# A recommendation tower on one core: zeroing shared out, a second one-hot buffer, the first table looked up whole, and the last tile's layers in two halves

## The chip, the cores and the metric

The kernel runs on 1 core of one Trainium2 chip. The metric is the device time of one execution in microseconds (us), the median of several runs. One profiled execution gives the rows that are read below; its times count from the start of its span.

## The reference, cut to what matters

512 samples, 26 embedding tables of 128 columns, float32 throughout.

```python
e = jnp.stack([tbl_0[ids[:, 0]], ..., tbl_25[ids[:, 25]]], axis=1)   # 512 x 26 x 128
combined = jnp.concatenate((dense[:, None, :], e), axis=1)           # 27 features
interactions = jnp.einsum('bfd,bgd->bfg', combined, combined)
z = concatenate((dense, interactions[:, iu, ju]), axis=1)            # upper triangle: 351 pairs
h = jnp.concatenate([z, dense], axis=1)                              # 607 columns
h = jnp.maximum(h @ W_top1 + b_top1, 0.0)                            # 607 x 512
h = jnp.maximum(h @ W_top2 + b_top2, 0.0)                            # 512 x 256
y = h @ W_top3                                                       # 256 x 1
```

Eight of the tables have 1,000 rows and are looked up on TensorE; the other 18 are gathered.

## The kernel before, in words

The 512 samples are four tiles of 128 (tile 3 is `LAST`). The order of the work is a list written by hand, `STEPS`; each engine walks it and does its own share of every step, in that order, with semaphores between the engines.

**The gathers.** GpSimd (POOL) issues 72 indirect DMAs, 18 features for each of the four tiles, in one row from the start (L383). TensorE (PE) transposes what has landed in groups of three or four features (step `group`, L622) into PSUM, and ScalarE (ACT) copies a group to `features_T` (L391). `GROUPS` lists the features of a group.

**The hot tables.** For each of the eight tables (step `hot`) PE spreads the ids over 125 partitions (L587), VectorE (DVE) compares them with the row numbers and so writes seven of the eight one-hot chunks of 125 x 512 (L505, two instructions of 2048 and 1536 columns), and ACT writes the eighth. The table is split in a high part (ACT, fp32r) and a low part (DVE, L515), and PE multiplies each of them with the one-hot chunks (L611, 16 matmuls of 512 columns). There is one `onehot` buffer, so DVE writes a chunk only once the lookup before has used it.

**The pairs.** Steps `pairs` and `spread`: PE multiplies the features of two samples at a time (L649; 58 columns of weights, 52 moving columns, in two column halves of the array), 16 matmuls in each of a tile's four parts. After two parts, half a tile, ACT and DVE copy the products to `pairs_T` with eight instructions each (L391 and L283). The pairs of features 12 and up are small; they go through DRAM and come back as `packed_T` (SP's queue, L357 and L363). For tile 3 there are two passes: `EARLY` (features 13 and up among themselves, L643), and `LATE` for the rest, once the last gathered features are there.

**The layers.** Layer 1 of a tile has five chunks: `"dense"`, 0, 1, 2 and `"packed"` (L686), four matmuls of 128 columns each; layer 2 has eight (L700), layer 3 two (L709). ACT and DVE apply the biases and the ReLU. A float32 matmul stands in the trace as two records, each with a weight load of its own (the PEld rows), a transpose and an fp32r matmul as one.

The tail of `STEPS`:

```python
STEPS += [("layer3", 1)] + group(3, 3) + [("layer2", 2)] + group(3, 4) + layer1(3, "dense")
STEPS += part(LATE, 0) + part(LATE, 1) + part(LATE, 2) + part(LATE, 3) + [("layer3", 2)]
STEPS += layer1(3, "packed", 0, 1, 2) + [("layer2", 3)] + [("layer3", 3)]
```

## Time and profile before

| | before |
|---|---|
| median of 3 runs | 116.73 us (115.96 to 116.82) |
| profiled execution | 116.79 us |
| its span, first to last instruction | 114.9 us |
| mean granted TensorE clock | 1.00 |
| busy share PE, weight loads, DVE, ACT, POOL | 86%, 70%, 61%, 66%, 61% |
| DMA | 12.46 MB, 108 GB/s |

The profiled execution stands for the median; 1.89 us of it lie outside the span. Busy shares are averages over stages with different limits, so the stages are read one by one.

### The profile page before, as it was taken

The numbers are of one execution on the slowest core, as the hardware profiler recorded it, in microseconds if no ns is written. First come the engines' busy times: TensorE is split into PE (matmuls) and PEld (weight loads), VectorE is DVE, ScalarE is ACT, GpSimd is POOL, SyncE is SP. The second block draws the span as 40 slices with busy tenths as digits, with TensorE's granted clock in tenths as the row PEclk, the third lists the DMA queues.
The fourth block names the chain that finished last, engine by engine and source line by source line (L and its number), as shares of the span: only waits on it lengthen the run. The fifth ranks groups of instructions, "written<-read, shape, count | busy, mean of one in ns | idle before, by whom it ended". The sixth has DMA issues, their size and how long they took to land.

```text
span 114.9 us, 3014 instructions
## 1 busy us (share of the span) xinstructions
PE 98.6 (86%) x1229; PEld 80.9 (70%) x1229; DVE 70.3 (61%) x133; ACT 75.3 (66%) x155; POOL 70.5 (61%) x79
## 2 busy tenths in 40 slices
PE   0268969899999899997987989899999897999892
PEld 0127747676868476775976968799999675988780
DVE  4779899989999999980454029607280054509121
ACT  7683069599999949796599029937288254829230
POOL 2777777677767776777777677677777760000000
PEclk9999999999999999999999999999999999999999
DMA  2899879998776221121122422233115211210000
GB/s 46 228 229 226 204 161 241 297 286 241 187 222 146 87 65 46 49 71 46 51 63 70 129 72 66 78 113 86 47 46 160 74 50 24 74 39 11 0 6 4
DMA packets 8700, 12.46 MB, mean 108 GB/s; under 512 B 2324, under 2 KB 5900, under 8 KB 8686
## 3 DMA queue, kind: packets, MB, share of 16 engines
q1 hardware_dynamic: 6382, 7.54, 24.6%
q0 software_dynamic: 2304, 4.72, 16.1%
q8 instruction: 10, 0.16, 0.6%
q14 instruction: 4, 0.03, 0.1%
HBM read 11.21 MB, written 1.05 MB: 107 GB/s over the span
## 4 chain that ended last, share of the span: by engine, by line
PE 41%; DVE 15%; issue 12%; ACT 11%; POOL 9%; DMA 7%; another core or an unknown queue 4%; ACTq 0%
PE mlp_ps L686 11%; POOL gathered L383 9%; DVE onehot L505 9%; PE dots_ps L649 8%; PE mlp_ps L611 7%; ACT pairs_T L391 5%; PE mlp_ps L700 5%; DMA gathered<-in_tbl_dram,ids_sb 5%; PE turn_ps L622 4%; ACT features_T L391 3%; PE dots_ps L643 3%; DVE pairs_T L283 3%; DVE table_lo L515 3%; DMA ids_sb<-in_ids_dram 2%
## 5 line engine op out<-in xcount | busy, mean ns | idle before, releaser
L383 POOL DMA_INDIRECT gathered<-in_tbl_dram,ids_sb x72 | 69.7, 967 | 23.3 <-issue 21.6
L283 DVE COPY pairs_T<-dots_ps 26x112 f32<-26x112 f32 (+4 forms) x80 | 19.6, 245 | 29.8 <-PE dots_ps L649 9.2
L505 DVE TENSOR_TENSOR onehot<-dots_ps,row_number 125x2048 fp32r<-125x2048 f32 (+1 forms) x16 | 31.6, 2015 | 1.9 <-PE dots_ps L587 1.4
L391 ACT ACTIVATE pairs_T<-dots_ps 26x112 f32<-26x112 f32 (+4 forms) x80 | 18.7, 234 | 17.5 <-PE dots_ps L649 5.4
L611 PE MATMUL mlp_ps<-onehot,table_hi 125*128 125x512 f32 x64 | 26.3, 432 | 2.5 <-DVE onehot L505 2.5
L611 PE MATMUL mlp_ps<-onehot,table_lo 125*128 125x512 f32 x64 | 24.7, 407 | 0.0
L391 ACT ACTIVATE features_T<-turn_ps 128x512 f32<-128x512 f32 (+1 forms) x21 | 20.7, 1029 | 1.1 <-PE turn_ps L622 1.1
L611 PEld LDWEIGHTS mlp_ps<-onehot,table_hi 125*128 125x128 f32 x64 | 12.9, 204 | 8.4 <-issue 5.4
L649 PE MATMUL dots_ps<-features_T 128*58 128x52 f32 x512 | 16.0, 217 | 1.4 <-issue 1.2
L649 PEld LDWEIGHTS dots_ps<-features_T 128*58 128x58 f32 x512 | 14.6, 133 | 2.9 <-issue 1.7
L611 PEld LDWEIGHTS mlp_ps<-onehot,table_lo 125*128 125x128 f32 x64 | 12.8, 200 | 2.6
L622 PE MATMUL turn_ps<-ident,gathered 128*128 128x128 f32 x72 | 11.4, 278 | 2.8 <-DMA gathered<-in_tbl_dram,ids_sb 2.4
L686 PE MATMUL mlp_ps<-pairs_T,w_pairs 128*128 128x128 f32 x96 | 12.2, 279 | 0.5 <-DVE pairs_T L283 0.4
L686 PEld LDWEIGHTS mlp_ps<-pairs_T,w_pairs 128*128 128x128 f32 x96 | 11.3, 192 | 0.9 <-ACT pairs_T L391 0.6
L622 PEld LDWEIGHTS turn_ps<-ident,gathered 128*128 128x128 f32 x72 | 8.3, 141 | 5.1 <-DMA gathered<-in_tbl_dram,ids_sb 3.9
L587 PE MATMUL dots_ps<-ids_rows,pick 26*125 26x512 f32 x16 | 6.7, 504 | 5.1 <-DVE ids_rows L540 5.1
L451 ACT ACTIVATE onehot<-dots_ps,minus_row 125x512 fp32r<-125x512 f32 x8 | 5.5, 686 | 8.2 <-PE mlp_ps L611 8.2
L515 DVE TENSOR_TENSOR table_lo<-table_sb,table_hi 125x512 fp32r<-125x512 f32 x16 | 10.2, 678 | 0.5 <-ACT table_hi L391 0.5
L391 ACT ACTIVATE table_hi<-table_sb 125x1024 fp32r<-125x1024 f32 x8 | 8.4, 1047 | 2.6 <-DMA table_sb<-in_tbl_dram 2.6
L391 ACT ACTIVATE features_T<-mlp_ps 128x512 f32<-128x512 f32 x8 | 8.9, 1108 | 0.9 <-PE mlp_ps L611 0.9
L520 DVE TENSOR_SCALAR h_T<-mlp_ps,cols_sb 128x128 f32<-128x128 f32 x12 | 3.8, 348 | 8.2 <-PE mlp_ps L686 5.3
L700 PE MATMUL mlp_ps<-h_T,w_sb 128*128 128x128 f32 x64 | 8.1, 279 | 0.3 <-ACT h_T L430 0.3
(38 smaller groups left out, 63.7 us busy)
## 6 DMA issues: line engine op xcount, KB each, us to landing
table_sb<-in_tbl_dram SPq DMA_DIRECT2D x8, 448.0 KB
gathered<-in_tbl_dram,ids_sb POOLq DMA_INDIRECT x72, 3.5
spread_dram<-pairs_T SPq DMA_DIRECT2D x4, 256.0 KB, 2.4
w_sb<-in_W_top_dram SPq DMA_DIRECT2D x1, 512.0 KB, 5.8
table_sb<-in_tbl_dram SPq DMA_DIRECT2D x8, 52.0 KB
...
```

Source lines behind the costliest of these rows:

```text
L283: last = copy(pairs_T[SLOTS * f0:SLOTS * f0 + rows, chunks.start:end, samples], src.rearrange("p b f -> p f b"))
L383: nc.gpsimd.indirect_dma_start(gathered[:, t, place[s], :], None, tables[s - 1], bass.IndirectOffsetOnAxis(ap=ids_sb[:, t, s - 1:s], axis= ...
L391: return nc.scalar.activation(dst, src, ACT.Copy)
L451: nc.scalar.activation(x, ids_ps(1, h), ACT.Abs, bias=minus_row[:, i:i + 1]).then_inc(s_distance, 1)
L505: nc.vector.tensor_tensor(onehot[:, chunks.start:chunks.stop, :], ids_ps(0, h).unsqueeze(1).to_broadcast(shape), row[:, chunks.start:chunk ...
L515: nc.vector.tensor_tensor(table_lo[:, h % SPLIT_BUFS, chunks, :], table_sb[:, h % TABLE_BUFS, chunks, :], table_hi[:, h % SPLIT_BUFS, chun ...
L587: last = nc.tensor.matmul(ids_ps(e, h), pick[:, s:s + 1].to_broadcast([NT, HP]), ids_rows[:, :], start=True, stop=True)
L611: last = nc.tensor.matmul(mlp_ps[:, h % 2, :], part[:, h % SPLIT_BUFS, c, :], onehot[:, c, :], start=(c == 0 and first), stop=(c == n - 1 ...
L622: last = nc.tensor.transpose(turn_ps[:, k % 2, i, :], gathered[:, t, place[s], :], ident[:, :])
L649: last = nc.tensor.matmul(dots_view(p, half)[2 * SLOTS * g:2 * SLOTS * g + rows, place, :, 0:COLS], x.rearrange("p w s -> p (w s)")[:, 1:1 ...
L686: last = nc.tensor.matmul(h1_sum(c), w[:, c * P:(c + 1) * P], x[:, tile_cols(t)], start=first and c % 2 == 0, stop=final, skip_group_check ...
L700: last = nc.tensor.matmul(h2_sum(m), w2_sb[:, c, m * P:(m + 1) * P], h1_T[:, c, t % 2, :], start=(c == 0), stop=(c == C1 - 1))
```

## The change

1. **Zeroing shared out.** DVE zeroed `pairs_T`, `w1_pairs` and `w1_packed`. Now DVE zeroes chunks 0 to 4 of `pairs_T` and `w1_pairs` (ahead of the first one-hot instead of behind the first `low_part`), and ACT chunks 5 and 6 of `pairs_T` and `w1_packed`. ACT no longer zeroes the two late groups of the last tile.
2. **Two sets of one-hot chunks** (`ONEHOT_BUFS = 2`). In exchange `gathered` holds three tiles instead of four; the gathers of tile 3 wait until tile 0's groups are turned.
3. **First table looked up whole** (`WHOLE = 1`). Its eight chunks are multiplied as float32 straight from `table_sb`, with no split on ACT and DVE.
4. **The last tile's layers in two halves** of 64 samples: layers 1 to 3 are issued twice with 64 moving columns, the second half with its sums in the free banks of `dots_ps`.
5. **The last group split**, (1, 3) and (5, 7); the `LATE` pairs take 12 columns of a sample instead of 26.
6. `STEPS` is written in another order.

```diff
 GROUPS = [(14, 17, 1), (21, 24, 1), (10, 12, 1), (4, 8, 2), (1, 7, 2)]
+LAST_GROUPS = GROUPS[:-1] + [(1, 3, 2), (5, 7, 2)]
-TABLE_BUFS, SPLIT_BUFS = 3, 2
+TABLE_BUFS, SPLIT_BUFS, ONEHOT_BUFS = 3, 2, 2
+GATHERED_BUFS = 3
+ZERO_BY_ACT = 5
...
-        STEPS += group(1, 3) + part(0, 0) + part(0, 1) + group(1, 4) + layer1(0, "dense") + part(0, 2)
-        STEPS += part(0, 3) + group(2, 0) + group(2, 1) + layer1(0, 2, 1, 0) + part(1, 0) + part(1, 1)
-        STEPS += part(1, 2) + layer1(0, "packed") + part(1, 3) + group(2, 2) + [("layer2", 0)] + group(2, 3)
-        STEPS += group(2, 4) + layer1(1, 0, 2) + part(2, 0) + part(2, 1) + layer1(1, 1, "dense") + part(2, 2)
...
+        STEPS += group(1, 3) + group(1, 4) + part(0, 0) + part(0, 1) + layer1(0, "dense") + part(0, 2)
+        STEPS += part(0, 3) + part(1, 0) + group(2, 0) + group(2, 1) + layer1(0, 1, 0) + part(1, 1) + part(1, 2)
+        STEPS += layer1(0, 2, "packed") + part(1, 3) + group(2, 2) + [("layer2", 0)] + group(2, 3)
+        STEPS += layer1(1, 0, 2) + group(2, 4) + part(2, 0) + part(2, 1) + part(2, 2)
...
+        STEPS += group(3, 3) + [("layer2", 2)] + group(3, 4) + group(3, 5) + [("layer3", 2)] + part(LATE, 0)
+        STEPS += part(LATE, 1) + part(LATE, 2) + part(LATE, 3) + layer1_half(0, "dense", 0, 1, 2)
+        STEPS += layer1_half(1, "dense", "packed", 0) + layer1_half(0, "packed") + layer1_half(1, 1, 2)
+        STEPS += [("layer2", 3, 0)] + [("layer2", 3, 1)] + [("layer3", 3, 0)] + [("layer3", 3, 1)]
...
+        def samples_of(t, *half):
+            return slice(half[0] * P // 2, (half[0] + 1) * P // 2) if half else slice(0, P)
...
+        def sum_bank(i, t, *half):
+            return dots_ps[:, i, BANK:2 * BANK] if half == (1,) else mlp_ps[:, i, :]
...
+                    if t >= GATHERED_BUFS:
+                        old = t - GATHERED_BUFS
+                        pool.wait_ge(s_turned, turn("group", old, min(g, len(groups_of[old]) - 1)) + 1)
...
+            zero(pairs_T[:, ZERO_BY_ACT:CHUNKS, :]).then_inc(s_pairs_zeroed, 1)
+            zero(w1_packed[:, :].unsqueeze(1)).then_inc(s_w1_zeroed, 1)
...
-                    if h:
-                        dve.wait_ge(s_onehot_used, chunks_before[h - 1] + min(chunks[-1] + 1, hot_chunks[h - 1]))
+                    if h >= ONEHOT_BUFS:
+                        old = h - ONEHOT_BUFS
+                        dve.wait_ge(s_onehot_used, chunks_before[old] + min(chunks[-1] + 1, hot_chunks[old]))
...
+                    if h < WHOLE:
+                        last = nc.tensor.matmul(mlp_ps[:, h % 2, :], table_sb[:, h % TABLE_BUFS, c, :], x.bitcast(F32),
+                                                start=c == 0, stop=c == n - 1)
...
-                        rows = SLOTS + NF - 1
+                        rows, cols = SLOTS + NF - 1, PACK if p == LATE else COLS
```

On PE, from the last transposes of tile 3 to the end of the program, before (a number behind x counts matmuls; L649 are the `LATE` pairs, L686, L700 and L709 layers 1, 2 and 3):

```order
L622 MATMUL turn_ps<-ident,gathered 128x128 x4
L686 MATMUL mlp_ps<-dense_T,w_dense 128x128 x4
L649 MATMUL dots_ps<-features_T 58x2x26 x64
L709 MATMUL turn_ps<-h_T,cols_sb 1x128 x2
L686 MATMUL mlp_ps<-packed_T,w_packed 128x128 x4
L686 MATMUL mlp_ps<-pairs_T,w_pairs 128x128 x12
L700 MATMUL mlp_ps<-h_T,w_sb 128x128 x8
L709 MATMUL turn_ps<-h_T,cols_sb 1x128 x2
```

The same place on PE in the changed kernel (L689 are the `LATE` pairs, L726, L740 and L750 the layers):

```order
L662 MATMUL turn_ps<-ident,gathered 128x128 x4
L750 MATMUL turn_ps<-h_T,cols_sb 1x128 x2
L689 MATMUL dots_ps<-features_T 58x2x12 x64
L726 MATMUL mlp_ps<-dense_T,w_dense 128x64 x4
L726 MATMUL mlp_ps<-pairs_T,w_pairs 128x64 x12
L726 MATMUL dots_ps<-dense_T,w_dense 128x64 x4
L726 MATMUL dots_ps<-packed_T,w_packed 128x64 x4
L726 MATMUL dots_ps<-pairs_T,w_pairs 128x64 x4
L726 MATMUL mlp_ps<-packed_T,w_packed 128x64 x4
L726 MATMUL dots_ps<-pairs_T,w_pairs 128x64 x8
L740 MATMUL mlp_ps<-h_T,w_sb 128x64 x8
L740 MATMUL dots_ps<-h_T,w_sb 128x64 x8
```

Behind the `LATE` pairs stood 16 matmuls of layer 1 and 8 of layer 2, of 128 columns; now 40 and 16 stand there, of 64 columns, since the dense chunk too has moved behind the pairs. Layer 3 of tile 2 has moved ahead of them.

On PE around the groups (2, 0) and (2, 1), which are the eight transposes of one row, before:

```order
L622 MATMUL turn_ps<-ident,gathered 128x128 x3
L649 MATMUL dots_ps<-features_T 58x2x26 x32
L622 MATMUL turn_ps<-ident,gathered 128x128 x4
L686 MATMUL mlp_ps<-dense_T,w_dense 128x128 x4
L649 MATMUL dots_ps<-features_T 58x2x26 x32
L622 MATMUL turn_ps<-ident,gathered 128x128 x8
L686 MATMUL mlp_ps<-pairs_T,w_pairs 128x128 x12
```

and in the changed kernel:

```order
L662 MATMUL turn_ps<-ident,gathered 128x128 x7
L689 MATMUL dots_ps<-features_T 58x2x26 x32
L726 MATMUL mlp_ps<-dense_T,w_dense 128x128 x4
L689 MATMUL dots_ps<-features_T 58x2x26 x48
L662 MATMUL turn_ps<-ident,gathered 128x128 x8
L726 MATMUL mlp_ps<-pairs_T,w_pairs 128x128 x8
```

The first 16 pairs matmuls of tile 1 (`part(1, 0)`) have moved ahead of the two groups.

## Rows read from the trace of the kernel before

**Rows 1.** Busy time by stage: us, then PE, PEld, DVE, ACT, POOL, clock, DMA, GB/s

```profile
8.94:31.39 22.45, 21.24 (x84) 15.83 (x85) 21.15 (x19) 15.48 (x19) 17.26 (x18) 1.00 0.90 233
31.39:52.95 21.56, 20.32 (x92) 15.29 (x91) 19.74 (x16) 18.24 (x22) 16.38 (x18) 1.00 0.35 96
52.95:73.91 20.96, 17.98 (x333) 15.93 (x332) 9.51 (x35) 14.29 (x42) 15.78 (x18) 1.00 0.25 69
73.91:101.29 27.38, 25.68 (x534) 23.22 (x534) 9.65 (x38) 15.98 (x47) 15.61 (x17) 1.00 0.28 78
101.29:113.35 12.06, 10.90 (x184) 9.50 (x184) 4.30 (x19) 4.79 (x21) 0.00 (x0) 1.00 0.03 8
```

**Rows 2.** Timeline of PE in the tail: start us, length, line, shapes, records

```profile
101.29 3.62 PE L649 MATMUL dots_ps<-features_T 128*58 128x52 f32 x128 [0.18 <-ACT features_T L391]
104.84 0.60 PE L709 MATMUL turn_ps<-h_T,cols_sb 128*1 128x128 f32 x4
105.37 1.16 PE L686 MATMUL mlp_ps<-packed_T,w_packed 124*128 124x128 f32 x8
106.96 2.92 PE L686 MATMUL mlp_ps<-pairs_T,w_pairs 128*128 128x128 f32 x24 [0.43 <-DVE pairs_T L283]
110.14 2.05 PE L700 MATMUL mlp_ps<-h_T,w_sb 128*128 128x128 f32 x16 [0.27 <-ACT h_T L430]
```

**Rows 3.** Timeline of ACT and DVE around the tail

```profile
100.19 1.05 ACT L391 ACTIVATE features_T<-turn_ps 128x512 f32<-128x512 f32 x1 [0.28 <-PE turn_ps L622]
...
103.25 3.56 DVE L283 COPY pairs_T<-dots_ps 26x48 f32<-26x48 f32 x16 [3.15 <-PE dots_ps L649]
```

**Rows 4.** Weight loads: three from the timeline, then durations (ns, min/median/max) by line

```profile
106.93 0.19 PEld L686 LDWEIGHTS mlp_ps<-pairs_T,w_pairs 128*128 128x128 f32 x1 [0.59 <-ACT pairs_T L391]
107.04 0.19 PEld L686 LDWEIGHTS mlp_ps<-pairs_T,w_pairs 128*128 128x128 f32 x1
112.12 0.09 PEld L709 LDWEIGHTS turn_ps<-h_T,cols_sb 128*1 128x1 f32 x2
...
L700 PEld LDWEIGHTS mlp_ps<-h_T,w_sb x64: 186/192/192, 71.1 to 111.8; 128*128 128x128 f32 x64
L649 PEld LDWEIGHTS dots_ps<-features_T x512: 127/133/134, 54.0 to 104.7; 128*58 128x58 f32 x171
L709 PEld LDWEIGHTS turn_ps<-h_T,cols_sb x16: 79/82/83, 83.2 to 112.6; 128*1 128x1 f32 x16
```

**Rows 5.** PE at the first lookup, and a later lookup in the chain

```profile
8.94 3.75 PE L611 MATMUL mlp_ps<-onehot,table_hi 125*128 125x512 f32 x8 [1.31 <-DVE onehot L505]
12.49 2.89 PE L611 MATMUL mlp_ps<-onehot,table_lo 125*128 125x512 f32 x8
...
49.02 3.90 PE mlp_ps L611 x16
```

**Rows 6.** Timeline of DVE and ACT: the first zeroing, and two one-hots in turn

```profile
1.56 3.04 DVE L530 MEMSET pairs_T<- 128x3584 f32 x1 [1.56 <-PEq L744]
36.46 3.95 DVE L505 TENSOR_TENSOR onehot<-dots_ps,row_number 125x2048 fp32r<-125x2048 f32 x2
41.52 3.95 DVE L505 TENSOR_TENSOR onehot<-dots_ps,row_number 125x2048 fp32r<-125x2048 f32 x2
...
2.03 2.79 ACT L396 ACTIVATE features_T<-ident 128x2560 f32<-128x2560 f32 x1
```

**Rows 7.** Gathers: three issues on POOL, and PE's wait for group (2, 1)

```profile
13.42 1.73 POOL L383 DMA_INDIRECT gathered<-in_tbl_dram,ids_sb  x1 [0.30 <-issue]
58.50 0.94 POOL L383 DMA_INDIRECT gathered<-in_tbl_dram,ids_sb  x1 [0.30 <-issue]
93.45 0.94 POOL L383 DMA_INDIRECT gathered<-in_tbl_dram,ids_sb  x1 [0.30 <-issue]
...
61.05 0.66 PE L622 MATMUL turn_ps<-ident,gathered 128*128 128x128 f32 x4 [1.15 <-DMA gathered<-in_tbl_dram,ids_sb]
```

**Rows 8.** Tile 0's pairs to DRAM, and the layer that needs them back

```profile
61.66 0.40 SPq L357 DMA_DIRECT2D spread_dram<-pairs_T  x1
...
68.51 1.16 PE L686 MATMUL mlp_ps<-packed_T,w_packed 124*128 124x128 f32 x8
```

More of the change, by code:

```diff
@@ L182, in dlrm_tower @@
         s_out = sem("s_out")
-        N_PADS = 1 + NG - EARLY_GROUPS
         def group(t, g):
@@ L202, in layer1, with layer1_half @@
             return [("layer1", t, q) for q in chunks]
+        def layer1_half(half, *chunks):
+            return [("layer1", LAST, q, half) for q in chunks]
         STEPS = [("rows",)] + [("hot", 0)] + group(0, 0) + group(0, 1) + [("hot", 1)] + group(0, 2)
-        STEPS += [("dense",)] + [("hot", 2)] + group(0, 3) + [("hot", 3)] + group(0, 4) + [("hot", 4)]
-        STEPS += [("hot", 5)] + group(1, 0) + [("hot", 6)] + group(1, 1) + group(1, 2) + [("hot", 7)]
-        STEPS += group(1, 3) + part(0, 0) + part(0, 1) + group(1, 4) + layer1(0, "dense") + part(0, 2)
@@ L213, in dlrm_tower @@
-        STEPS += layer1(2, 2) + part(EARLY, 1) + part(EARLY, 2) + layer1(2, "packed") + part(EARLY, 3)
-        STEPS += [("layer3", 1)] + group(3, 3) + [("layer2", 2)] + group(3, 4) + layer1(3, "dense")
-        STEPS += part(LATE, 0) + part(LATE, 1) + part(LATE, 2) + part(LATE, 3) + [("layer3", 2)]
-        STEPS += layer1(3, "packed", 0, 1, 2) + [("layer2", 3)] + [("layer3", 3)]
-        chunks_of = [[step[2] for step in STEPS if step[:2] == ("layer1", t)] for t in range(TILES)]
-        assert all(sorted(map(str, x)) == sorted(map(str, [*range(WIDE), "dense", "packed"])) for x in chunks_of)
+        STEPS += [("hot", 2)] + group(0, 3) + [("hot", 3)] + group(0, 4) + [("hot", 4)] + [("dense",)]
@@ new lines, in dlrm_tower @@
+        STEPS += layer1(1, "packed", 1, "dense") + part(2, 3) + [("layer3", 0)] + [("layer2", 1)] + group(3, 0)
+        STEPS += layer1(2, "dense", 2) + group(3, 1) + group(3, 2) + layer1(2, 0, 1) + part(EARLY, 0)
+        STEPS += part(EARLY, 1) + part(EARLY, 2) + layer1(2, "packed") + part(EARLY, 3) + [("layer3", 1)]
+        STEPS += group(3, 3) + [("layer2", 2)] + group(3, 4) + group(3, 5) + [("layer3", 2)] + part(LATE, 0)
+        STEPS += part(LATE, 1) + part(LATE, 2) + part(LATE, 3) + layer1_half(0, "dense", 0, 1, 2)
@@ new lines, in dlrm_tower @@
+        STEPS += layer1_half(1, "dense", "packed", 0) + layer1_half(0, "packed") + layer1_half(1, 1, 2)
+        STEPS += [("layer2", 3, 0)] + [("layer2", 3, 1)] + [("layer3", 3, 0)] + [("layer3", 3, 1)]
+        PARTS_OF = [(t,) for t in range(LAST)] + [(LAST, 0), (LAST, 1)]
+        chunks_of = {part: [step[2] for step in STEPS if step[0] == "layer1" and (step[1], *step[3:]) == part]
+                     for part in PARTS_OF}
+        assert all(sorted(map(str, x)) == sorted(map(str, [*range(WIDE), "dense", "packed"])) for x in chunks_of.values())
@@ L248, in dots_view @@
         def dots_view(p, half):
-            return dots_ps[:, (2 * p + half) % 2, :].rearrange("p (b w s) -> p b w s", w=2, s=SLOTS)
+            slots = SLOTS // 2 if p == LATE else SLOTS
+            x = dots_ps[:, (2 * p + half) % 2, 0:PER_QUAD * slots]
+            return x.rearrange("p (b w s) -> p b w s", w=2, s=slots)
         def early_view(half):
@@ L671, in layer1 @@
                 if first_wide:
-                    wait_spread(pe, moved_halves(LATE if t == LAST else t))
+                    wait_spread(pe, moved_halves(LATE, *half) if t == LAST else moved_halves(t))
                 if q == "packed":
@@ L685, in layer1 @@
                         w, x = w1_pairs[:, q, :], pairs_T[:, q, :]
-                    last = nc.tensor.matmul(h1_sum(c), w[:, c * P:(c + 1) * P], x[:, tile_cols(t)],
+                    last = nc.tensor.matmul(h1_sum(c, t, *half), w[:, c * P:(c + 1) * P], x[:, columns(t, *half)],
                                             start=first and c % 2 == 0, stop=final, skip_group_check=True)
```

228 lines of the change are left out of this document (121 added, 107 removed).

## The prediction

> **What bounds the kernel now.** I first read the busy time by stage [rows 1]. Up to 31.39 us and again up to 52.95 (the hot tables) PE and DVE are both close to full. DVE sets the pace there: its one-hots start 5.06 us apart [rows 6], while the sixteen matmuls of a lookup need 3.90 us [rows 5]. From 52.95 on PE is the busiest engine, 17.98 of 20.96 us and 25.68 of 27.38. In the tail, from 101.29, PE is busy 10.90 of 12.06 us and everything behind the last gathered features stands in a line: pairs, copies, layer 1, 2, 3 [rows 2].
>
> Beside this runs a clock of its own, the gathers. POOL issues one every 1.25 us. The forty-fourth starts at 58.50, ends at 59.44 and has landed at 61.05, where PE has waited 1.15 us for it [rows 7]: 1.61 us from its end to its landing. The seventy-second and last starts at 93.45, so it is there at 93.45 + 0.94 + 1.61 = 96.0 us. Nothing that PE or DVE save in the hot phase moves these two times, and the waiting PE at 61.05 takes away nearly all that is saved ahead of it.
>
> So I cut the span in two: the head, up to the start of the `LATE` pairs (101.29 us, I call it T0), and the tail, the 12.06 us from there to 113.35.
>
> **The head, part by part.** *Zeroing.* DVE's first memset falls from 3584 to 2560 columns: 3.04 x 2560/3584 = 2.17 us [rows 6], so the first lookup can start up to 0.87 us earlier. ACT gets 1024 + 512 columns more, at 2.79/2560 us each 1.7 us, and loses its first table split; it then still waits for the second table. The second memset of DVE falls into its wait for the spread ids. Cost nothing; were the cover gone, at most 1.7 us at the start.
>
> *First table whole.* At the first lookup the granted clock reads 1.00, yet eight matmuls of 512 columns take 12.49 - 8.94 = 3.55 us, 0.44 each, and a later lookup takes 3.90/16 = 0.24 each [rows 5]: that is TensorE's lower level of 1.2 GHz and then the upper one of 2.4. Before this PE had done little. Whole, a chunk costs two float32 records, each as long as two of these: 8 x 2 x 0.87 = 14 us if all ran at the lower level, 7.7 at the upper. With a start at 8.1 and the rise near 14.2, as now, it is about seven records at 0.87 and nine at 0.45: an end near 18.1 us, 2.9 later than now (12.49 + 2.89 - 0.17). Against it, DVE has the second one-hot ready long before, and with two buffers PE no longer waits for DVE in the later lookups, and its steps shrink from 5.06 us to some 4.85 (3.90 of matmuls, the rest spread ids and transposes), so seven of them give back about 1.5 us, and the pauses between the first lookups about 1 us more. The hot phase ends within 1 us of now.
>
> *Gathers.* What then stands at group (2, 1) is the same landing. The one long issue, 1.73 us at 13.42, against 0.94 otherwise [rows 7], lies beside a DVE memset and subtractions which the change takes away or moves: between 0 and 0.8 us earlier for every later gather. The Trainium skill (SBUF — State Buffer, section "SBUF: two separate sides") says that a VectorE float32 copy in a fast mode locks GpSimd out of writing descriptors; by it the whole 0.8 us would come back, and the trace agrees as far as this one issue goes. The new wait of POOL on `s_turned` is for tile 0's groups, turned some 40 us before.
>
> *Order.* PE has 16 pairs matmuls done before the wait at 61.05 (a quarter of 3.55 us: 0.89), and the dense chunk of tile 3 goes from before T0 to behind it (8 records, 0.9). That is 1.8 us less work between 61.05 and T0. Against it: layer 3 of tile 2 now stands ahead of T0 (0.53 us, half hidden by the last copy), and layer 1 of tile 0 needs the packed pairs: from SP's issue at 61.66 to their use at 68.51 are 6.85 us [rows 8]. The pairs of tile 0 can now be copied some 1 us earlier, so the packed chunk comes at about 67.5, and PE waits there; a group copy of 1.05 us [rows 3] that had layer 1 of tile 1 as its cover now stands bare. The split of the last group makes the last copy some 0.59 instead of 1.05 us. I put T0 1.0 us earlier, at 100.3; the ends are 101.8 (the hot phase ends 1 us late and nothing comes back) and 96.9 (the last landing at 96.0, two transposes and a short copy, with all work before it done).
>
> **The tail.** Here I choose by the weight loads. Each record of a float32 matmul has one. Two loads of 128 columns with nothing but each other to wait for start at 106.93 and 107.04, 0.11 us apart; two of one column start within 0.01 us (both lie in 0.09 us, where one lasts 0.08) [rows 4]. Durations say the same: 82 ns for one column, 133 for 58, 192 for 128, so 0.87 ns a column and 0.11 us for 128. The stream of layer 1 runs at (2.92 - 0.39)/23 = 0.11 us a record [rows 2]. With 128 moving columns the streaming takes about as long: layer 3's four records, with one weight column and 128 moving ones, need 105.37 - 104.84 = 0.53 us, 0.13 each [rows 2]. So the rows of before don't show which of the two holds a record. With 64 moving columns the streaming halves and the load doesn't: the 128 weight columns are the same. So a matmul of half a tile costs what one of a whole tile costs, and the last tile's layers cost twice.
>
> The Trainium skill (TensorE: Matmul & The Clock Gate, section "LDWEIGHTS (loading the stationary operand)") says that a load takes its columns divided by 1.2 in ns, whatever the rows, 107 ns for 128; the 0.11 us here agree.
>
> From T0, in `STEPS` order: the `LATE` pairs 3.55 us as before (to 104.84), since the load of 58 columns stays and only the moving columns fall from 52 to 24; two loads share the array's halves, 0.05 each, and the pair of records takes 2 x 0.028. The first half's copies start at T0 + 1.96 and the two halves take 3.56 as now [rows 3], so they are done at T0 + 5.5, under the dense and first-half chunks. Then 40 matmuls, 80 records x 0.111 = 8.9 us of layer 1, with no wait in them. Layer 2 has 32 records, 3.55 us, and all its ReLUs but the last lie under PE's other half. From its last record on it goes as now: 3.21 us from 110.14 to the end, less 16 x 0.111, is 1.43. The sum is 3.55 + 8.9 + 3.55 + 1.43 = 17.4, with 0.1 for changes between operands 17.5 us, against 12.06: **5.4 us more**.
>
> Head and tail: 116.79 - 1.0 + 5.4 = **121.2 us**. The profiled execution and the median (116.73) differ by less than this sum can tell.
>
> **The rivals.** *Streaming holds the layers (faster).* If weight loads run faster than the rows suggest when the streaming lets them, 64 columns cost 0.056 us a record, and the `LATE` pairs shrink to about 2.1 us. Then copies bound the first half: first half at T0 + 2.9, second at T0 + 4.7, layer 1 ends near T0 + 7.4, layer 2 adds 1.8 and the end 1.4: 10.6 us, 1.4 less than now. With the head 116.79 - 1.0 - 1.4 = 114.4. It decides from a load below about 0.06 us. For it speaks that loads and streaming overlap; against it the 0.11 us between two loads that wait for nothing else, and the durations by columns. The Trainium skill (same page, section "Back-to-back issue gap") lists about 60 cycles for 1 to 64 moving columns against 134 for 128, taken by themselves; by that table the halves would be cheap, as in this rival.
>
> *The head runs into the last gather.* If PE's waits go as well, T0 is 96.9 and the end 101.29 - 96.9 = 4.4 us earlier: 116.79 - 4.4 + 5.4 = 117.8. Against it speaks PE's work, 25.68 of 27.38 us in the last stage of the head; it would need every wait between 52.95 and T0 (3.0 + 1.7 us) to go.
>
> *The head slips.* If the first table runs at the lower level to its end (14 us) and the packed wait adds to it, T0 is 101.8: 122.7, with 0.5 for a slower stream of records 123.2.
>
> *The halves do nothing.* If the copies hid more of the first half than I count, nothing changes: PE has no wait there, so its record count alone sets the tail.
>
> **How the numbers follow.** My forecast has 0.62, the streaming rival 0.14, the gather rival 0.12, the slipped head 0.12. The range goes from 117.8 to 123.2: it takes in the last three cases with their bounds, nearly 0.86, and leaves out the streaming one. About 1% (1.2 us) is what a measurement of this kernel can tell from no change: faster is the streaming rival, 0.14; within 1% is half of the gather rival, 0.06; slower the rest, 0.80.
>
> **What would show it.** In the changed trace, records of layers 1 and 2 with 64 columns about 0.11 us apart (0.056 in the rival); `LATE` pairs in 3.5 us (2.1); T0 near 100.3; the last gather issued at 92.6 to 93.5; the first lookup's end near 18 us; DVE's one-hots no longer 5.06 us apart without a pause; PE waiting for the packed pairs of tile 0 near 67 us. I am wrong if the half-tile records come closer than 0.08 us, or if T0 comes before 98.5.

## The result and the profile after

The changed kernel takes **123.15 us** (median of 4 runs: 122.85, 122.89, 123.41, 125.4), the kernel before 116.78 beside it (115.96 to 117.53). The ratio is 1.054, 95% interval 1.0445 to 1.0632: slower by 5.4%. The forecast of 121.2 was 1.95 us too low; the measured time lies 0.05 us inside the end of its range (117.8 to 123.2). The profiled execution took 122.85 us with a span of 121.0, 6.06 us more than the 116.79 of before. Some runs of a kernel are over 1.5% slower than its fastest, most of them with a mean granted clock under 1.0; a median counts them and a ratio leaves them out.

The busy time by stage of the changed kernel, with the columns of [rows 1]; the third line ends where the hot phase ends, the fifth at T0:

```profile
7.90:24.00 16.10, 14.54 (x44) 7.97 (x44) 12.21 (x10) 9.59 (x12) 12.75 (x12) 1.00 0.72 173
24.00:31.00 7.00, 7.00 (x25) 5.12 (x26) 4.80 (x4) 2.86 (x5) 5.17 (x7) 0.76 1.06 265
31.00:54.50 23.50, 23.50 (x107) 18.02 (x108) 21.12 (x18) 19.44 (x24) 18.01 (x19) 1.00 0.50 119
54.50:74.90 20.40, 17.53 (x334) 16.04 (x332) 9.51 (x35) 14.52 (x42) 15.52 (x17) 1.00 0.27 72
74.90:102.30 27.40, 24.97 (x530) 22.33 (x530) 9.65 (x38) 15.71 (x48) 16.11 (x18) 1.00 0.29 79
102.30:119.40 17.10, 16.90 (x249) 16.47 (x248) 4.86 (x22) 5.56 (x25) 0.00 (x0) 1.00 0.02 6
```

The last line is the tail, 17.10 us against 12.06: **5.04 us more**, with PE busy 16.90 of them. T0 stands at 102.30 against 101.29: **1.01 us later**, where I had put it 1.0 earlier. Beside [rows 1] the hot phase ends 1.55 us late (54.50, 52.95); the next stage takes 20.40 instead of 20.96 and gives 0.56 back; the one up to T0 takes 27.40 instead of 27.38 and gives nothing.

The timeline of PE in the tail, beside [rows 2]:

```profile
102.30 3.60 PE L689 MATMUL dots_ps<-features_T 128*58 128x24 f32 x128
105.83 1.11 PE L726 MATMUL mlp_ps<-dense_T,w_dense 128*128 128x64 f32 x8
106.77 2.84 PE L726 MATMUL mlp_ps<-pairs_T,w_pairs 128*128 128x64 f32 x24
109.45 1.06 PE L726 MATMUL dots_ps<-dense_T,w_dense 128*128 128x64 f32 x8
...
114.81 1.95 PE L740 MATMUL mlp_ps<-h_T,w_sb 128*128 128x64 f32 x16
118.48 0.72 PE L750 MATMUL turn_ps<-h_T,cols_sb 128*1 128x64 f32 x8
...
118.54 0.39 PE L750 MATMUL turn_ps<-h_T,cols_sb 128*1 128x64 f32 x4
118.59 0.39 PE L750 MATMUL turn_ps<-h_T,cols_sb 128*1 128x64 f32 x4
```

Read the starts. Eight records of layer 1 with 64 moving columns take 110.35 - 109.45 = 0.90 us (the next group starts at 110.35), twenty-four take 109.45 - 106.77 = 2.68: 0.112 each, as with 128. The 80 of layer 1 take 114.81 - 105.83 = 8.98 us, the 32 of layer 2 3.67. The `LATE` pairs take 3.53 us, though their moving columns went from 52 to 24. No wait stands in any of these rows. The last two rows look into layer 3, whose records have 64 moving columns too, but one weight column: they start at 118.48, 118.54 and 118.59, 0.055 us apart.

In the head, PE at the first lookup, at its first long wait, and in the third lookup ([rows 5] before), as the timeline has them:

```profile
7.92 9.06 PE L645 MATMUL mlp_ps<-onehot,table_sb 125*128 125x512 f32 x16
16.82 1.04 PE L662 MATMUL turn_ps<-ident,gathered 128*128 128x128 f32 x8
23.93 0.55 PE L662 MATMUL turn_ps<-ident,gathered 128*128 128x128 f32 x3 [1.56 <-DMA gathered<-in_tbl_dram,ids_sb]
27.00 0.63 PE L652 MATMUL mlp_ps<-onehot,table_lo 125*128 125x512 f32 x1
27.43 0.63 PE L648 MATMUL mlp_ps<-onehot,table_hi 125*128 125x512 f32 x1
29.75 0.39 PE L652 MATMUL mlp_ps<-onehot,table_lo 125*128 125x512 f32 x1
29.98 0.39 PE L648 MATMUL mlp_ps<-onehot,table_hi 125*128 125x512 f32 x1
```

After the wait of 1.56 us for group (0, 2) the granted clock of the stage reads 0.76 (the second line of the table by stage). From 25.72 to 28.71 the records stand 0.43 us apart instead of 0.23, the distance of TensorE's lower level of 1.2 GHz: seven records at 0.2 us more each, 1.4 us. In this execution the pause costs about twice its length. Not every pause does: PE waits 1.87 us at 16.82 in experiment 12 and 2.74 us at 50.95 in experiment 10, and the records behind stay 0.23 us apart. Nor is the fall of the clock shown to be what makes the kernel slow: the one of its runs whose clock stayed at 1.0 took 123.41 us, the two at 0.986 took 122.85 and 122.89.

Why the group is late: POOL's issues and DVE's subtractions, and the table loads that SP issues after them (the issue of 1.73 us in [rows 7] is the counterpart):

```profile
13.40 3.13 POOL L421 DMA_INDIRECT gathered<-in_tbl_dram,ids_sb  x1 [0.30 <-issue]
...
13.23 2.47 DVE L547 TENSOR_TENSOR table_lo<-table_sb,table_hi 125x512 fp32r<-125x512 f32 x4
...
17.02 0.31 SPq L354 DMA_DIRECT2D table_sb<-in_tbl_dram  x1
```

DVE now makes the second table's and the third table's low parts in a row, four subtractions from 13.23 to 15.70. The POOL issue that starts at 13.40 ends at 16.53, 0.8 us after them. Every later gather is 1.4 to 1.8 us later than before: the last is issued at 95.25, before at 93.45 [rows 7]. And no table buffer comes free before the first lookup's end, so the transfers of three tables and the weights are all issued between 17.02 and 21.21 us, beside group (0, 2); before, their first was issued at 11.68.

The two causes can be told apart by the eleventh issue, the last of group (0, 2): in the changed kernel, and before with PE's first use of the group:

```profile
18.09 0.94 POOL L421 DMA_INDIRECT gathered<-in_tbl_dram,ids_sb  x1 [0.31 <-issue]
...
16.71 0.94 POOL L383 DMA_INDIRECT gathered<-in_tbl_dram,ids_sb  x1 [0.30 <-issue]
22.15 0.55 PE L622 MATMUL turn_ps<-ident,gathered 128*128 128x128 f32 x3 [0.30 <-DMA gathered<-in_tbl_dram,ids_sb]
```

It ends at 19.03 instead of 17.65, 1.38 us later, and the group lands 4.90 us after that instead of 4.50. So of the 1.78 us (23.93 less 22.15) 1.4 are the long issue and 0.4 the slower landing beside the table loads.

How the lateness reaches T0, at group (2, 1) and at the packed pairs of tile 0:

```profile
63.04 0.40 SPq L392 DMA_DIRECT2D spread_dram<-pairs_T  x1
63.43 0.66 PE L662 MATMUL turn_ps<-ident,gathered 128*128 128x128 f32 x4 [1.30 <-DMA gathered<-in_tbl_dram,ids_sb]
69.48 1.16 PE L726 MATMUL mlp_ps<-packed_T,w_packed 124*128 124x128 f32 x8 [0.48 <-DMA packed_T<-spread_dram]
```

PE waits 1.30 us for group (2, 1), which lands 2.38 us later than before (61.05 [rows 7]). With this alone PE would reach the packed chunk at 69.00. But the pairs of tile 0 start behind the hot phase, 1.77 us later than before (55.85, 54.08), and their packed part is not back until 69.48. The packed chunk stands 0.97 us later than before (68.51 [rows 8]), and T0 1.01 later.

### The profile page after: what moved, and what is told of

Same layout as the page of the kernel before. It is cut to its first block, busy times and chain, and to the rows that moved or that the text cites. A ratio compares the mean times of both kernels' runs of the same rounds, so it can differ in the third digit from the quotient of the medians.

```text
span 121.0 us, 3138 instructions
## 1 busy us (share of the span) xinstructions
PE 106.9 (88%) x1289; PEld 87.0 (72%) x1289; DVE 68.4 (57%) x134; ACT 74.2 (61%) x159; POOL 72.1 (60%) x79
## 3 DMA queue, kind: packets, MB, share of 16 engines
HBM read 11.21 MB, written 1.05 MB: 101 GB/s over the span
## 4 chain that ended last, share of the span: by engine, by line
PE 66%; DMA 10%; POOL 10%; issue 5%; ACT 4%; DVE 2%; SPq 2%
PE mlp_ps L726 14%; PE mlp_ps L648 11%; PE dots_ps L689 10%; POOL gathered L421 10%; PE mlp_ps L652 10%; DMA gathered<-in_tbl_dram,ids_sb 5%; PE turn_ps L662 5%; PE mlp_ps L740 5%; PE dots_ps L726 4%; PE dots_ps L683 3%; PE dots_ps L621 3%; ACT features_T L429 2%; DMA spread_dram<-pairs_T 2%; PE turn_ps L750 2%; DMA ids_sb<-in_ids_dram 2%
## 5 line engine op out<-in xcount | busy, mean ns | idle before, releaser
L537 DVE TENSOR_TENSOR onehot<-dots_ps,row_number 125x2048 fp32r<-125x2048 f32 (+3 forms) x17 | 31.5, 1901 | 3.3 <-issue 3.3
L648 PE MATMUL mlp_ps<-onehot,table_hi 125*128 125x512 f32 x56 | 23.6, 421 | 0.0
L652 PE MATMUL mlp_ps<-onehot,table_lo 125*128 125x512 f32 x56 | 22.8, 408 | 0.0
L429 ACT ACTIVATE features_T<-turn_ps 128x512 f32<-128x512 f32 (+2 forms) x22 | 20.5, 979 | 3.8 <-PE turn_ps L662 3.6
L689 PE MATMUL dots_ps<-features_T 128*58 128x52 f32 (+1 forms) x512 | 15.3, 216 | 1.5 <-ACT features_T L429 1.1
L689 PEld LDWEIGHTS dots_ps<-features_T 128*58 128x58 f32 x512 | 14.4, 133 | 2.7 <-ACT features_T L429 1.6
L648 PEld LDWEIGHTS mlp_ps<-onehot,table_hi 125*128 125x128 f32 x56 | 11.1, 198 | 4.4 <-issue 1.8
L726 PE MATMUL mlp_ps<-pairs_T,w_pairs 128*128 128x128 f32 (+1 forms) x96 | 12.0, 277 | 0.7 <-ACT h_T L469 0.7
L726 PEld LDWEIGHTS mlp_ps<-pairs_T,w_pairs 128*128 128x128 f32 x96 | 11.3, 192 | 1.0 <-issue 0.9
L552 DVE TENSOR_SCALAR h_T<-mlp_ps,cols_sb 128x128 f32<-128x128 f32 (+1 forms) x12 | 3.6, 331 | 10.4 <-PE mlp_ps L726 7.8
L645 PE MATMUL mlp_ps<-onehot,table_sb 125*128 125x512 f32 x16 | 9.1, 731 | 0.0
L740 PE MATMUL mlp_ps<-h_T,w_sb 128*128 128x128 f32 (+1 forms) x64 | 7.9, 277 | 0.0
```

The source lines that it names most:

```text
L429: return nc.scalar.activation(dst, src, ACT.Copy)
L537: nc.vector.tensor_tensor(onehot[:, h % ONEHOT_BUFS, chunks.start:chunks.stop, :], ids_ps(0, h).unsqueeze(1).to_broadcast(shape), row[:, c ...
L645: last = nc.tensor.matmul(mlp_ps[:, h % 2, :], table_sb[:, h % TABLE_BUFS, c, :], x.bitcast(F32), start=c == 0, stop=c == n - 1)
L648: nc.tensor.matmul(mlp_ps[:, h % 2, :], table_hi[:, h % SPLIT_BUFS, c, :], x, start=c == 0, stop=False)
L652: last = nc.tensor.matmul(mlp_ps[:, h % 2, :], table_lo[:, h % SPLIT_BUFS, c, :], x, start=False, stop=c == n - 1)
L689: last = nc.tensor.matmul(dots_view(p, half)[2 * SLOTS * g:2 * SLOTS * g + rows, place, :, 0:cols], x.rearrange("p w s -> p (w s)")[:, 1:1 ...
```

## The experiments

Each ratio is to runs of the kernel before made beside the experiment; their median was 117.67 us (first to fourth), 116.95 (fifth to eighth), 116.25 (ninth to eleventh), 116.04 (twelfth).

**1. The last tile in one piece.** The changed kernel, with its end as one tile:

```diff
-        STEPS += part(LATE, 1) + part(LATE, 2) + part(LATE, 3) + layer1_half(0, "dense", 0, 1, 2)
-        STEPS += layer1_half(1, "dense", "packed", 0) + layer1_half(0, "packed") + layer1_half(1, 1, 2)
-        STEPS += [("layer2", 3, 0)] + [("layer2", 3, 1)] + [("layer3", 3, 0)] + [("layer3", 3, 1)]
+        STEPS += part(LATE, 1) + part(LATE, 2) + part(LATE, 3) + layer1(3, "dense", "packed", 0, 1, 2)
+        STEPS += [("layer2", 3)] + [("layer3", 3)]
```

> The changed kernel with one part undone: the last tile's layers in one piece of 128 samples, dense and packed chunks first, then chunks 0, 1, 2. Weight-load theory (a record costs its load of 128 columns, 0.11 us, however few columns stream): layers 1 and 2 fall from 112 to 56 records, the tail from 17.1 back to about 12.1 us, 117.8 us in all. Rival (the tail is longer because the dense chunk and the layers now stand behind the pairs, not because of the halves): the tail stays at 15 us or more, 121 to 123 us.

119.02 us (117.53 to 120.81), ratio 1.013 [0.991, 1.035]: 1.2 us above my number, and 4.1 us under the changed kernel. Its profile has this tail, from its first row to its last:

```profile
103.78 3.60 PE L688 MATMUL dots_ps<-features_T 128*58 128x24 f32 x128
...
114.59 0.90 PE L749 MATMUL turn_ps<-h_T,cols_sb 128*1 128x128 f32 x4
```

From 103.78 to the end of layer 3 at 115.49 are 11.7 us, against 118.48 + 0.72 - 102.30 = 16.9 with the halves: 5.2 us. The dense chunk stands behind the pairs in both, so this is the price of the halves alone. The head was not better here: T0 at 103.78. Its issues on POOL took 0.94 us each, but PE waited elsewhere:

```profile
46.92 1.06 ACT L428 ACTIVATE table_hi<-table_sb 125x1024 fp32r<-125x1024 f32 x1 [3.15 <-DMA table_sb<-in_tbl_dram]
51.65 0.77 PE L647 MATMUL mlp_ps<-onehot,table_hi 125*128 125x512 f32 x1 [3.01 <-DVE onehot L536]
```

The last hot table landed at 46.92, so DVE's last subtractions, the one-hot behind them and the last lookup came late; the granted clock of the records behind (51.65 to 53.00) is 0.50.

**2. The halves alone.** The kernel before with the last tile in two halves and the `LATE` pairs at 24 moving columns (`slots` halved). With the changed order of this tail the dense chunk moves from ahead of the `LATE` pairs to behind them (the first pair of lines):

```diff
-        STEPS += [("layer3", 1)] + group(3, 3) + [("layer2", 2)] + group(3, 4) + layer1(3, "dense")
+        STEPS += [("layer3", 1)] + group(3, 3) + [("layer2", 2)] + group(3, 4)
...
-        STEPS += layer1(3, "packed", 0, 1, 2) + [("layer2", 3)] + [("layer3", 3)]
+        STEPS += layer1_half(0, "dense", 0, 1, 2)
+        STEPS += layer1_half(1, "dense", "packed", 0) + layer1_half(0, "packed") + layer1_half(1, 1, 2)
+        STEPS += [("layer2", 3, 0)] + [("layer2", 3, 1)] + [("layer3", 3, 0)] + [("layer3", 3, 1)]
```

> The kernel before with one part of the change alone: the last tile's layers in two halves, with the LATE pairs at 12 columns, in the changed kernel's order from the LATE pairs on. Weight-load theory: the tail grows from 12.1 to about 17.1 us, 121.8 us in all. Rival (the loss is an interplay with the rest of the change, such as the later gathers): 118 us or less.

122.17 us (121.17 to 122.3, clock 1.0 in all), ratio 1.045 [1.030, 1.060]. T0 stays where it was (101.20; a wait of 1.11 us for the group's copy stands where the dense chunk stood), and the eight records of 64 columns take 0.89 us (108.88 to 109.77):

```profile
101.20 3.60 PE L674 MATMUL dots_ps<-features_T 128*58 128x24 f32 x128 [1.11 <-ACT features_T L414]
108.88 1.06 PE L711 MATMUL dots_ps<-dense_T,w_dense 128*128 128x64 f32 x8
109.77 1.06 PE L711 MATMUL dots_ps<-packed_T,w_packed 124*128 124x64 f32 x8
```

This one part, with the dense chunk that moved with it, carries 4.5 of the loss of 6.4 us by the medians and 5.5 by the spans.

**3. Quarter-size halves.** The changed kernel with 16 of the 64 samples in each half; the other 96 samples of the last tile are left out (their outputs are zeros, which POOL writes at the start):

```diff
-            return slice(half[0] * P // 2, (half[0] + 1) * P // 2) if half else slice(0, P)
+            return slice(half[0] * P // 2, half[0] * P // 2 + P // 8) if half else slice(0, P)
```

> The changed kernel, in which the layers of the last tile take only the first 16 of each half's 64 samples; the outputs of the other 96 samples of that tile are left out. The records are as many, with 16 moving columns instead of 64, and the same 128 weight columns. Weight-load theory: the records stay 0.11 us apart and the tail 17 us, 122.7 us in all (ReLUs are shorter, 0.2 us). Rival (the streaming holds a record): a quarter of the columns takes at least 4 us off the tail, under 119 us.

134.14 us (130.54 to 135.67, mean clock 0.901 to 0.919 in the four runs). Two stages of its tail, then PE's rows:

```profile
108.32:109.24 0.92, 0.92 (x13) 0.92 (x9) 0.85 (x5) 0.86 (x5) 0.00 (x0) 1.00 0.00 0
109.24:114.31 5.07, 5.07 (x26) 5.07 (x26) 0.99 (x5) 0.89 (x5) 0.00 (x0) 0.51 0.00 0
```

```profile
108.32 1.06 PE L727 MATMUL mlp_ps<-dense_T,w_dense 128*128 128x16 f32 x8
114.31 1.87 PE L727 MATMUL dots_ps<-dense_T,w_dense 128*128 128x16 f32 x8
116.02 1.87 PE L727 MATMUL dots_ps<-packed_T,w_packed 124*128 124x16 f32 x8
...
131.47 0.61 PE L751 MATMUL turn_ps<-h_T,cols_sb 128*1 128x16 f32 x8
```

The first eight records, at a clock of 1.00, take 0.92 us: 0.115 each, with an eighth of the moving columns of a whole tile. Streaming doesn't hold them. A fixed price of every record doesn't either: layer 3's records with one weight column come 0.055 us apart (118.48 to 118.59 above). What is left is the load of 128 columns. Then my number of 122.7 failed on something that I had not thought of: the granted clock falls to 0.51, the lower level, and stays there, and the records stand (116.02 - 114.31)/8 = 0.214 us apart. The weight load of 128 columns costs 0.11 us at the upper level and twice that at the lower one, which is the same conclusion from the other side: at the lower level too (0.50 from 131.47 on) the eight records of layer 3, with 16 moving columns and one weight column, take 0.61 us in all. The Trainium skill (TensorE: Matmul & The Clock Gate, section "LDWEIGHTS (loading the stationary operand)") gives 107 ns for 128 columns; the records of 16 and of 64 columns agree at the upper level, and those at the lower level take twice as long.

**4. The subtractions apart.** The changed kernel, DVE's second low part ahead of the second one-hot, so that only two subtractions stand in a row:

```diff
                     if a[0] + 1 == WHOLE:
-                        one_hot(a[0] + 1)
                         low_part(a[0] + 1)
+                        one_hot(a[0] + 1)
```

> The changed kernel with low_part(1) put back ahead of one_hot(1) on DVE, so that two and two of the four subtractions stand apart instead of four in a row. Lock theory (the gather issue of 3.13 us at 13.40 lasts as long as DVE's subtractions beside it): the longest issue falls below 2.2 us, group (2, 1) comes about 1.2 us earlier than 63.4, PE's wait for group (0, 2) shrinks and with it the stretch at the lower clock; about 121.5 us. Rival (the gathers are late for the table loads' traffic): the issue stays over 3 us and the time at 122.9.

121.94 and 121.64 us in the two runs at clock 1.0, where the changed kernel took 123.41; 124.92 and 127.06 in the two others, at 0.986 and 0.973. The median of 123.43 is no better than the changed kernel's. No issue on POOL takes over 1.11 us there, the last starts at 93.19, and the waits for groups (0, 2) and (2, 1) are gone. T0 is 101.39: 0.9 us of the head came back, not 2. The rows say what PE waits for now:

```profile
62.29 2.02 PE L726 MATMUL mlp_ps<-pairs_T,w_pairs 128*128 128x128 f32 x16 [0.55 <-DVE pairs_T L299]
68.56 1.16 PE L726 MATMUL mlp_ps<-packed_T,w_packed 124*128 124x128 f32 x8 [1.32 <-DMA packed_T<-spread_dram]
77.58 2.77 PE L689 MATMUL dots_ps<-features_T 128*58 128x52 f32 x96 [1.11 <-ACT features_T L429]
```

The packed pairs come back too late for a layer that now asks for them sooner (in the changed kernel 6.4 us from SP's issue at 63.04 to their use at 69.48, as in [rows 8]), and the group copy stands bare with 1.11 us, as it does in the changed kernel. Both were named in the prediction. The pairs of tile 0 start 0.84 us earlier than in the changed kernel (55.01), the packed chunk stands 0.92 earlier (68.56) and T0 0.91: with the gathers on time it is the packed pairs that PE waits for there.

**5 to 8. Is it the table buffers?** My theory was that the whole first table holds its buffer until 16.8 us and delays the later loads. Four kernels: the first table split as before (`WHOLE = 0`, fifth), the same with the last tile in one piece (sixth), a fourth table buffer (seventh), and the kernel before with only the zeroing and the two sets of one-hots changed (eighth; old order, split first table, whole last tile).

```diff
-WHOLE = 1
+WHOLE = 0
```

```diff
-TABLE_BUFS, SPLIT_BUFS, ONEHOT_BUFS = 3, 2, 2
+TABLE_BUFS, SPLIT_BUFS, ONEHOT_BUFS = 4, 2, 2
```

```diff
-TABLE_BUFS, SPLIT_BUFS = 3, 2
+TABLE_BUFS, SPLIT_BUFS, ONEHOT_BUFS = 3, 2, 2
+ZERO_BY_ACT = 5
```

> The changed kernel with the first table split again in a high and a low part, on ACT and DVE, as before; everything else as changed, the halves too. Buffer theory (the whole table holds its table_sb buffer to the end of the first lookup, 17.0 us, so that SP loads table 3 and all behind it 5 us later; DMA idles from 12 to 17 us, and then the loads crowd the gathers): table 3 is loaded before 12 us again, group (0, 2) has landed by 22.2, the wait at 22 to 24 us and the stretch at the lower clock are gone, the pairs start near T0 = 100.3 instead of 102.3, 120.9 us in all. Rival (the whole table costs nothing, the gathers are late for DVE's four subtractions alone): still 122.9 us.

> The changed kernel with the first table split again and the last tile's layers in one piece; zeroing, two one-hot sets, the split last group and the new order stay. Both theories of mine together: 122.9 - 2.0 - 5.0 = 115.9 us, 1 us faster than the kernel before. If the two losses are not additive (the gather wait returns): 117 us or more.

> The changed kernel with four table buffers instead of three, nothing else: the first table is still looked up whole, but table 3 need not wait for its buffer. Buffer theory: SP issues table 3 at about 6 us, no DMA pause at 12 to 17 us, group (0, 2) on time, 121.2 us. Rival (the whole lookup itself, 9.1 us instead of 6.3, makes the head late): the buffer changes nothing, 122.9 us.

> The kernel before with only the zeroing shared out and the two sets of one-hot chunks (gathered in three buffers, the LATE pairs at 12 columns); steps, groups, layers and the split of the first table as before. DVE no longer sets the pace of the lookups, but the gathers set the next stage: within 1 us of the kernel before, 116.2 us. If the order of the changed kernel is what lets the freed time through, this one is slower than the previous run by 0.5 to 1 us.

Fifth: 125.36 us, ratio 1.073 [1.067, 1.079]. Sixth: 120.44, 1.030 [1.024, 1.037]. Seventh: 124.15, 1.058 [1.047, 1.068]. Eighth: 121.46, 1.035 [1.025, 1.045]. The theory fell: without the whole first table the kernel is slower still, and a fourth buffer gains nothing. All four show a new, longer pause of PE: 5.75, 6.18 and 5.98 us at 20.8 us in the fifth, sixth and eighth, and 2.46 us at 30.56 in the profiled run of the seventh, its slowest. In the sixth:

```profile
9.45 3.22 POOL L420 DMA_INDIRECT gathered<-in_tbl_dram,ids_sb  x1 [0.31 <-issue]
...
20.83 1.12 PE L661 MATMUL turn_ps<-ident,gathered 128*128 128x128 f32 x4 [6.18 <-DMA gathered<-in_tbl_dram,ids_sb]
```

```profile
15.00:20.80 5.80, 0.00 (x0) 0.00 (x0) 1.91 (x3) 1.93 (x3) 4.28 (x6) 0.87 1.05 266
20.80:27.00 6.20, 6.17 (x17) 4.41 (x18) 3.82 (x2) 2.47 (x3) 4.68 (x6) 0.57 0.67 165
```

PE does nothing from 15.0 to 20.8 us while the DMA engines are full (1.05, 266 GB/s), and then works with a granted clock of 0.57. The eighth has it too (5.98 us at 20.79) with an issue on POOL of 1.87 us, so the pause doesn't hang on the long issue alone. Two things follow. Fifth less sixth is 4.92 us: the halves again. And the sixth, which has the new order and the split last group, is 1.0 us faster than the eighth, which has the old ones; the intervals of their ratios overlap, so this difference is not shown.

**9 and 11. Loads held for the gathers.** If the pause comes from table loads that compete with the gathers, SP should wait for group (0, 1) ahead of table 3 and for group (0, 2) ahead of table 4. Added to the sixth kernel (ninth) and to the kernel before (eleventh):

```diff
+                if h in (3, 4):
+                    sp.wait_ge(s_gathered[0][h - 2], 16 * len(group_slots[0][h - 2]))
                 sp.dma_start(table_sb[0:MOST, h % TABLE_BUFS, 0:n, :], rows[0:MOST]).then_inc(s_table[h], 16)
```

> The run with the first table split and the layers whole (120.4 us), with one more wait: SP loads table 3 only when group (0, 1) has landed, and table 4 and what follows only when group (0, 2) has. Traffic theory (tables 3 and 4 and two weight blocks, issued at 10.7 to 13.5 us, keep the DMA engines full and the gather of group (0, 1) waits behind them until 20.8 us; PE idles 6.2 us and its granted clock falls for the next 6 us): group (0, 1) lands by 16 us, no stretch at the lower clock, 115.5 us or less. Rival (the long issues on POOL beside DVE's subtractions make the group late): group (0, 1) stays at 20 us, 120 us in all.

> The kernel before with the same two waits on SP and nothing else. There table 3 is issued at 11.7 and group (0, 1) lands at 16.7 us, with PE idle 0.9 us. Traffic theory: group (0, 1) lands a little earlier, the executions in which the clock falls (118 to 121 us) become rarer, and the median is 116 us. If the held loads make the later tables late instead, PE waits for them and the time is 117.5 us or more.

Ninth: 119.19 us, ratio 1.023 [1.019, 1.027]. Eleventh: 117.66, 1.012 [1.008, 1.016], slower than the kernel before. In the ninth:

```profile
16.79 0.85 PE L663 MATMUL turn_ps<-ident,gathered 128*128 128x128 f32 x4 [1.84 <-DMA gathered<-in_tbl_dram,ids_sb]
53.59 0.47 PE L651 MATMUL mlp_ps<-onehot,table_hi 125*128 125x512 f32 x1 [2.87 <-DVE onehot L539]
```

The group is there at 16.79 instead of 20.83 with the same long issue on POOL (3.18 us): the competition on the DMA engines was 4 us of its lateness. But of these 4 us only about 1 shows in the time (ratio 1.023 against 1.030). The intervals of the two ratios overlap, so even this is not clear of noise. The granted clock still reads 0.68 and 0.75 in the same two stretches of its profiled execution (121.29 us, the slowest of six; the mean clock of the other five is 0.971). And PE waits 2.87 us ahead of the last lookup; since it waits 3.01 us there in experiment 1, with no load held, the holding is not shown to cause this. My number, at most 115.5, missed by 3.7.

**10. What is left without the halves and the long issue.** The first and the fourth edit together:

```diff
-                        one_hot(a[0] + 1)
                         low_part(a[0] + 1)
+                        one_hot(a[0] + 1)
...
-        STEPS += [("layer2", 3, 0)] + [("layer2", 3, 1)] + [("layer3", 3, 0)] + [("layer3", 3, 1)]
+        STEPS += [("layer2", 3)] + [("layer3", 3)]
```

> The changed kernel with the layers whole and the subtractions apart (two edits that were each tried alone), the first table still looked up whole. Runs whose clock never fell stood at 117.5 and 121.8 us for one edit each, the halves cost 5.0, so 116.7 us if the edits add, with little of the time at the lower clock. If the pause of PE ahead of a late table returns as with the layers whole alone: 118 us or more.

118.45 us (116.47 to 121.05, 12 runs), ratio 1.011 [1.006, 1.016]. I had expected 116.7 if the two edits add and 118 or more if the late table returns. It returned: PE waits 2.74 us at 50.95 for the last table's one-hot and 1.45 us at 69.72 for the packed pairs.

**12. The order alone.** The sixth kernel with the zeroing, the one set of one-hots and its comparisons put back, so that the new order and the split last group remain (with three buffers for `gathered` and the `LATE` pairs at 24 moving columns):

```diff
-TABLE_BUFS, SPLIT_BUFS, ONEHOT_BUFS = 3, 2, 2
+TABLE_BUFS, SPLIT_BUFS, ONEHOT_BUFS = 3, 2, 1
-    compares = [[range(0, n // 2), range(n // 2, n - 1)] for n in hot_chunks]
+    compares = [[range(c, min(c + 4, n - 1)) for c in range(0, n - 1, 4)] for n in hot_chunks]
```

> The kernel before with two parts of the change alone, the new order of the steps and the last group in two pieces (with the third set of gathered features reused and the late pairs at 24 moving columns, which come with them); zeroing, one set of one-hots with its three comparisons, the split first table and the last tile in one piece are as before. If the order itself is worth something and the lost time came in with the first stage (zeroing and the two sets of one-hots), PE does not wait over 2 us for groups (0, 1) or (0, 2), the granted clock stays up to 30 us, and T0 comes at about 100.3 us (the group 2 of tile 3's layer work and the short last copy): 115.5 us, ratio 0.985 to 0.995. That is also what the earlier pair of kernels says, in which the new order took 1.0 us off the old one with the first stage changed (120.44 against 121.46). If the order only shifts work from one wait to another, the bare group copy of about 1.1 us and the wait for the packed pairs take it back: 116.2 to 117.3, ratio within 0.5% of 1.

116.37 us against 116.04, ratio 1.0005 [0.996, 1.005]: no difference.

```profile
62.15 0.66 PE L658 MATMUL turn_ps<-ident,gathered 128*128 128x128 f32 x4 [1.93 <-DMA gathered<-in_tbl_dram,ids_sb]
100.70 3.60 PE L685 MATMUL dots_ps<-features_T 128*58 128x24 f32 x128
104.23 1.16 PE L722 MATMUL mlp_ps<-dense_T,w_dense 128*128 128x128 f32 x8
```

T0 is 100.70 and the dense chunk of 1.0 us (104.23 to 105.23) stands behind it, yet from T0 to the end of layer 3 are 11.7 us, as before (101.29 to 113.02), where layer 3 of tile 2 and a wait stood in its place. The 0.6 us of T0 are in the span (114.3 against 114.9), but the runs of the kernel before beside this one have spans from 113.7 to 115.2: they are not shown to be a gain. PE reaches group (2, 1) at 60.22, before at 59.90, and waits longer there because the group lands 1.10 us later (62.15); why it does is not shown. The 1.6 us from 100.70 to the changed kernel's 102.30 came in, by these two profiles, with the first stage: the zeroing, the two sets of one-hots and the whole first table.

## Why the prediction was right or wrong

**The tail: right, by its mechanism and within 0.4 us.** Forecast 17.5 us, measured 17.10. Terms: pairs 3.55 (3.53), layer 1 8.9 (8.98), layer 2 3.55 (3.67), the end 1.43 (0.92, from 118.48 to 119.40), 0.1 for changes between operands. The end was over-sized: I had carried over the ReLU and the layer 3 of a whole tile. Experiments 1 and 5 less 6 put the halves' price at 5.2 and 4.9 us, experiment 2 at 4.5 to 5.5 with the dense chunk moved (by the medians and by the spans of 120.4 and 114.9), and experiment 3 showed that the moving columns don't set it. The streaming rival is out, and with it the use I made of the table of the Trainium skill (TensorE: Matmul & The Clock Gate, section "Back-to-back issue gap"), which lists matmuls taken by themselves: the records of 16 and 64 columns here are 0.115 and 0.112 us apart, each with its own load of 128 columns.

**The head: wrong by 2.0 us, and by sign.** T0 came 1.01 us later, not 1.0 earlier. Two of its steps failed and a third held in part.

- *Gathers, "between 0 and 0.8 us earlier".* I read the long issue of 1.73 us as something that the change takes away. It moved four subtractions into one row beside the same issue, which then took 3.13 us; all later gathers came 1.4 to 1.8 us later. With the subtractions apart (experiment 4) the last issue was at 93.19, 0.26 earlier than before: inside the step. From the last issue's end group (2, 1) also took 2.18 us to land (61.25 to 63.43), not the 1.61 that I carried over.
- *The hot phase ends within 1 us of now.* It ended 1.55 us later. The first lookup ended at 16.82, better than my 18.1, because the granted clock rose sooner: the records stand about 0.85 us apart up to 11.47 and 0.43 from 12.10 on. The second lookup started only 0.48 us later than before (18.44, 17.96). But where I had counted on 1 us less of pauses between the first lookups, one of 1.56 us stood at group (0, 2) and cost about 1.4 more in clock: the fourth lookup started 2.95 us late (31.51, 28.56). Through the packed pairs of tile 0, which I had at 67.5 and which came at 69.48, this reached T0.
- *Two sets of one-hots shorten the steps from 5.06 to 4.85 us.* They did for PE: from the fourth lookup to the last it never waits, and the lookups start 4.81 us apart on average (31.51 to 50.76, four steps), before 5.1 (28.56 to 49.02). Of the 2.95 us 1.2 came back. But PE drew on DVE's lead: the fourth one-hot started 6.3 us ahead of its lookup (25.22), the last 2.4 (48.33). DVE's own work is still 5.06 us a table, and by that it would set the pace again once the lead is used up: the subtractions start at 36.86, the one-hot at 38.06, the next subtractions at 41.92. That could have been read from [rows 6] and the two subtractions of a table; I looked at PE's 3.90 us alone.

```profile
36.86 1.28 DVE L547 TENSOR_TENSOR table_lo<-table_sb,table_hi 125x512 fp32r<-125x512 f32 x2
38.06 3.95 DVE L537 TENSOR_TENSOR onehot<-dots_ps,row_number 125x2048 fp32r<-125x2048 f32 x2
41.92 1.28 DVE L547 TENSOR_TENSOR table_lo<-table_sb,table_hi 125x512 fp32r<-125x512 f32 x2
...
31.51 0.50 PE L648 MATMUL mlp_ps<-onehot,table_hi 125*128 125x512 f32 x1
50.76 0.47 PE L648 MATMUL mlp_ps<-onehot,table_hi 125*128 125x512 f32 x1
```

The rival "the head slips" came nearest and had the wrong cause: not the first table, which was early, but a late group. Its T0 of 101.8 was passed by 0.5 us. That the time still lies inside the range, by 0.05 us, is luck: the head missed by 2.0 us, 0.4 us less of tail took part of that back, and the median lies 0.3 us above the profiled execution. The step on the order is not confirmed: alone it gave T0 at 100.70 and no change of the time.

**What stays open.** How long an issue on POOL takes beside DVE's subtractions isn't settled. In experiment 1 the same four subtractions ran from 13.23 to 15.76, POOL's issues started at 13.19 and 14.43 and took 0.94 us each; where they ran from 13.23 in other kernels an issue started at 13.29, 13.31 or 13.40 and took 3.23, 3.22 or 3.13 (experiments 3 and 7, the changed kernel). The Trainium skill (SBUF — State Buffer, section "SBUF: two separate sides") tells of an exclusive lock between VectorE and GpSimd that goes to whichever starts first; the issues of 13.19 and of 13.29 to 13.40 around DVE's 13.23 agree, the undisturbed issue at 14.43 doesn't. Nor did I separate the two sets of one-hots from the shared zeroing in experiment 8, so which of them brings the pause at group (0, 1) is not shown. Nor is it shown why the last table lands late in experiments 1, 4, 9 and 10 (waits of 1.11 to 3.01 us ahead of the last lookup). No kernel here beats the one before.
